# Three rearrangements in an audio tower's attention loop: band transposes, h transposes, layer norms

### What does this kernel compute?

```python
def reference(x, tok_W, ..., fc1_w, fc1_b, fc2_w, fc2_b):      # x: 8 x 750 x 80, fp32
    # token layer: 5 frames side by side (746 tokens x 400) into C = 128 channels, relu, batch norm
    y = relu(einsum('blk,ok->blo', windows(x), tok_W) + tok_b)
    h = (y - mean(y, (0, 1))) * rsqrt(var(y, (0, 1)) + EPS) * gamma + beta
    # attention of the layer norm on itself, no projections
    z = layernorm(h)
    h = h + softmax(z @ z.T, -1) @ z
    # feed-forward on the low band of a Haar transform of the second layer norm
    n = layernorm(h)
    ll, lh, hl, hh = haar_dwt2(n)
    ll_new = gelu(interp(ll, 128) @ fc1_w.T + fc1_b) @ fc2_w.T + fc2_b
    return h + haar_idwt2(ll_new, lh, hl, hh)
```

### What was edited?

The transposes of the band of batch b - 2 stand behind the first scores of batch b; its copy to SBUF stands behind the first exponential. The transposes of `h` are split into four after the third tile of scores and two after the fourth. The two layer norms are finished in calls of their own, six columns each, the second layer norm's first. ScalarE does half of `second_norm` before it splits z and half after. In the last batch the band of batch 6 is still transposed within attention(7). The diff, cut to its core:

```diff
-            for turn in range(B + 1):
-                lo, hi = NT if turn == 0 else 0, 2 * NT if turn < B - 1 else NT
-                pool.wait_ge(ln_step, LN_STEPS * turn + 5)
-                pool.tensor_tensor(ln_rstd[:, lo:hi], ln_var[:, lo:hi], minus_half[:, 0:hi - lo], ALU.pow)\
-                    .then_inc(rstd_ok, 1)
+            for b in range(B + 1):
+                if b > 0:
+                    pool.wait_ge(ln2_step, LN_STEPS * (b - 1) + 5)
+                    pool.tensor_tensor(ln_rstd[:, 0:NT], ln_var[:, 0:NT], minus_half[:, 0:NT], ALU.pow)\
+                        .then_inc(rstd2_ok, 1)
+                if b < B - 1:
+                    pool.wait_ge(ln1_step, LN_STEPS * b + 5)
+                    pool.tensor_tensor(ln_rstd[:, NT:], ln_var[:, NT:], minus_half[:, 0:NT], ALU.pow)\
+                        .then_inc(rstd1_ok, 1)
...
+            H_SPLIT = 4
+
+            def transpose_h(b, lo, hi):
+                if lo == 0:
+                    pe.wait_ge(h_ch_ok, b + NB)
+                    pe.wait_ge(h_ok, b)
+                    if not (isinstance(b, int) and b < 3):
+                        pe.wait_ge(ll_t_ok, b - 1)
+                for i in range(lo, hi):
                     at = tile_cols(i)
                     last = nc.tensor.transpose(h_ps[:, i, :], h_ch[:, at:at + P], ident)
                 last.then_inc(h_tr, 1)
 
             def transpose_ll(b, dst):
                 pe.wait_ge(ll_lo_ok, b + 1)
+                if dst is ll_ps and not (isinstance(b, int) and b == B - 2):
+                    pe.wait_ge(h_ok, b + 3)
...
                 scores(b, 0)
+                if not (isinstance(b, int) and b < 2):
+                    transpose_ll(b - 2, ll_ps)
                 scores(b, 1)
+                scores(b, 2)
                 if not last:
-                    transpose_h(b + 1)
-                for i in range(2, NT):
-                    scores(b, i)
+                    transpose_h(b + 1, 0, H_SPLIT)
+                scores(b, 3)
+                if not last:
+                    transpose_h(b + 1, H_SPLIT, NT)
+                scores(b, 4)
+                scores(b, 5)
                 attend(b, u, 0)
                 attend(b, u, 1)
                 if last:
...
                     hidden(0)
                 attend(b, u, 2)
                 if last:
+                    pe.wait_ge(ll_t_ok, b)
                     transpose_ll(b - 1, ll_ps)
                 attend(b, u, 3)
                 if last:
                     hidden(1)
                 attend(b, u, 4)
-                if not (first or last):
-                    pe.wait_ge(h_ok, b + 2)
-                    transpose_ll(b - 1, ll_ps)
                 attend(b, u, 5)
 
             start_attention()
             attention(0, 0, first=True)
-            with pe.Fori(0, B // 2 - 1) as i:
+            attention(1, 1)
+            with pe.Fori(1, B // 2 - 1) as i:
+                attention(2 * i, 0)
                 attention(2 * i + 1, 1)
-                attention(2 * i + 2, 0)
+            attention(B - 2, 0)
...
-                    act.wait_ge(h_tr, b - 1)
+                    act.wait_ge(h_tr, 2 * b - 2)
...
-            def second_norm(b):
-
-                act.wait_ge(off_ok, b + 1)
-                act.wait_ge(r_ok, b + 1)
-                for i in range(NT):
+            def second_norm(b, lo=0, hi=NT):
+
+                if lo == 0:
+                    act.wait_ge(off_ok, b + 1)
+                    act.wait_ge(r_ok, b + 1)
+                for i in range(lo, hi):
                     last = nc.scalar.activation(n[:, i, :], h2[:, i, :], ACT.Identity,
                                                 bias=ln_off[:, i:i + 1], scale=ln_rstd[:, i:i + 1])
-                last.then_inc(n_ok, 1)
+                if hi == NT:
+                    last.then_inc(n_ok, 1)
...
                     exponentials(b, i)
+                    if i == 0 and not (isinstance(b, int) and b < 2):
+                        copy_ll(b - 2, ll_ps)
+                if not first:
+                    second_norm(b - 1, 0, NB)
                 if not last:
                     split_hi(b + 1, 1 - u, 0)
                     split_hi(b + 1, 1 - u, 1)
                 if not first:
-                    second_norm(b - 1)
+                    second_norm(b - 1, NB, NT)
                 if not last:
                     copy_h(b + 1, 1 - u)
                 if not last and not (isinstance(b, int) and b == B - 2):
                     normalise_channels(b + 2)
                 if last:
                     gelu(0, 0)
-                if not first:
                     copy_ll(b - 1, ll_ps)
-                if last:
                     gelu(1, 1)
...
-            def first_stats(b, u):
-                dve.wait_ge(h_tr, b)
-                for i in range(NT):
-                    last = nc.vector.bn_stats(ln[:, NT + i, :], h_ps[:, i, :])
-                last.then_inc(st2_ok, 1)
-
-            def layer_norms(lo, hi, turn, stats):
-
-
-                at = LN_STEPS * turn
-                dve.wait_ge(st2_ok, stats)
-                nc.vector.tensor_tensor(ln_dif[:, lo:hi], ln[:, lo:hi, 1], ln[:, lo:hi, 4], ALU.subtract)\
-                  .then_inc(ln_step, 1)
-                nc.vector.tensor_tensor(ln_sum[:, lo:hi, :], ln[:, lo:hi, 1:3], ln[:, lo:hi, 4:6], ALU.add)\
-                  .then_inc(ln_step, 1)
-                dve.wait_ge(ln_step, at + 2)
-                nc.vector.scalar_tensor_tensor(ln_sq[:, lo:hi], ln_dif[:, lo:hi], 0.25, ln_dif[:, lo:hi],
-                                               ALU.mult, ALU.mult).then_inc(ln_step, 1)
-                nc.vector.tensor_scalar(ln_y[:, lo:hi], ln_sum[:, lo:hi, 1], 1.0 / C, EPS, ALU.mult, ALU.add)\
-                  .then_inc(ln_step, 1)
-                dve.wait_ge(ln_step, at + 4)
-                nc.vector.tensor_tensor(ln_var[:, lo:hi], ln_y[:, lo:hi], ln_sq[:, lo:hi], ALU.add).then_inc(ln_step, 1)
-                nc.vector.tensor_scalar(ln_mean[:, lo:hi], ln_sum[:, lo:hi, 0], 0.5, None, ALU.mult)\
-                  .then_inc(ln_step, 1)
-                dve.wait_ge(ln_step, at + 6)
-                dve.wait_ge(rstd_ok, turn + 1)
-
-            def second_offsets():
-
+            def first_stats(b):
+                for lo, hi in ((0, 4), (4, NT)):
+                    dve.wait_ge(h_tr, 2 * b - 1 if lo == 0 else 2 * b)
+                    for i in range(lo, hi):
+                        last = nc.vector.bn_stats(ln[:, NT + i, :], h_ps[:, i, :])
+                last.then_inc(st1_ok, 1)
+
+            def moments(lo, turn, stats, step):
+
+
+                cols, at = slice(lo, lo + NT), LN_STEPS * turn
+                dve.wait_ge(stats, turn + 1)
+                nc.vector.tensor_tensor(ln_dif[:, cols], ln[:, cols, 1], ln[:, cols, 4], ALU.subtract)\
+                  .then_inc(step, 1)
+                nc.vector.tensor_tensor(ln_sum[:, cols, :], ln[:, cols, 1:3], ln[:, cols, 4:6], ALU.add)\
+                  .then_inc(step, 1)
+                dve.wait_ge(step, at + 2)
+                nc.vector.scalar_tensor_tensor(ln_sq[:, cols], ln_dif[:, cols], 0.25, ln_dif[:, cols],
+                                               ALU.mult, ALU.mult).then_inc(step, 1)
+                nc.vector.tensor_scalar(ln_y[:, cols], ln_sum[:, cols, 1], 1.0 / C, EPS, ALU.mult, ALU.add)\
+                  .then_inc(step, 1)
+                dve.wait_ge(step, at + 4)
+                nc.vector.tensor_tensor(ln_var[:, cols], ln_y[:, cols], ln_sq[:, cols], ALU.add).then_inc(step, 1)
+                nc.vector.tensor_scalar(ln_mean[:, cols], ln_sum[:, cols, 0], 0.5, None, ALU.mult).then_inc(step, 1)
+                dve.wait_ge(step, at + 6)
+
+            def second_moments(b):
+                moments(0, b, st2_ok, ln2_step)
+
+            def first_moments(b):
+                moments(NT, b - 1, st1_ok, ln1_step)
+
+            def second_offsets(b):
+
+                dve.wait_ge(rstd2_ok, b + 1)
                 nc.vector.scalar_tensor_tensor(ln_off[:, :], ln_mean[:, 0:NT], -1.0, ln_rstd[:, 0:NT],
                                                ALU.mult, ALU.mult).then_inc(off_ok, 1)
...
+                dve.wait_ge(rstd1_ok, b)
...
             def attention(b, u, first=False, last=False):
                 if not first:
                     add_attention(b - 1, 1 - u)
+                    second_moments(b - 1)
                 if not last:
-                    first_stats(b + 1, 1 - u)
-                layer_norms(NT if first else 0, NT if last else 2 * NT, b, 2 * b + 1 if not last else 2 * B - 2)
+                    first_stats(b + 1)
+                    first_moments(b + 1)
                 if not first:
-                    second_offsets()
+                    second_offsets(b - 1)
                 if not last:
                     first_norm(b + 1, 1 - u)
                 if not first:
                     band(b - 1)
-                if not first:
                     residual(b - 1)
...
```

(15 more changed lines are left out.)

### What did one profiled run look like?

One profiled execution on the slowest core, in us unless ns is written; L12 is line 12 of the kernel. 1 busy time (PEld: TensorE's weight loads), 2 busy tenths in 40 slices (PEclk: granted clock), 3 DMA queues, 4 the chain that ended last, 5 costly groups with the idle time before them and its releaser, 6 DMA issues.

```text
span 211.9 us, 4084 instructions
## 1 busy us (share of the span) xinstructions
PE 199.2 (94%) x1384; PEld 161.6 (76%) x1384; DVE 127.4 (60%) x426; ACT 123.5 (58%) x216; POOL 22.6 (11%) x37
## 2 busy tenths in 40 slices
PE   7999999989899998998998998998998999999991
PEld 3899999965479788787778778778778679857651
DVE  1454333448373756946956956956956806369893
ACT  2453344336773468568468478478476598279530
POOL 2000000013220040040040040040040010020000
PEclk9999999999999999999999999999999999999999
DMA  5554420000003003003003003003003000004346
GB/s 151 118 136 86 107 63 0 0 0 2 2 3 74 0 3 74 0 5 74 0 0 76 0 0 74 0 0 74 0 0 74 0 5 0 0 3 144 103 130 202
DMA packets 26212, 9.44 MB, mean 45 GB/s; under 512 B 19128, under 2 KB 26136, under 8 KB 26200
## 3 DMA queue, kind: packets, MB, share of 16 engines
q1 hardware_dynamic: 25510, 8.64, 17.4%
q10 hardware_dynamic: 690, 0.65, 0.9%
HBM read 3.48 MB, written 3.06 MB: 31 GB/s over the span
## 4 chain that ended last, share of the span: by engine, by line
PE 58%; DVE 20%; ACT 8%; POOL 7%; issue 5%; DVEq 0%; ACTq 0%
PE bank L394 16%; PE bank L519 12%; ACT n L725 7%; POOL ln_rstd L337 6%; DVE z L961 5%; PE bank L551 4%; PE bank L502 4%; PE bank L503 4%; PE bank L504 4%; DVE ln L911 3%; PE bank L538 2%; PE bank L347 2%; PE bank L539 2%; PE bank L474 2%; PE bank L481 2%
## 5 line engine op out<-in xcount | busy, mean ns | idle before, releaser
L519 PE MATMUL bank<-z,e 128*128 128x129 f32 (+1 forms) x576 | 68.1, 276 | 0.0
L519 PEld LDWEIGHTS bank<-z,e 128*128 128x128 f32 (+1 forms) x576 | 66.8, 190 | 0.9
L711 ACT ACTIVATE e<-bank,shift_c 128x746 f32<-128x746 f32 x48 | 42.4, 883 | 25.6 <-PE bank L504 24.1
L503 PE MATMUL bank<-zt 128*128 128x373 f16 x96 | 30.9, 322 | 0.1
L504 PE MATMUL bank<-zt 128*128 128x373 f16 x96 | 30.9, 322 | 0.0
L502 PE MATMUL bank<-zt 128*128 128x373 f16 x94 | 30.4, 323 | 0.2
L337 POOL TENSOR_TENSOR ln_rstd<-ln_var,minus_half 128x12 f32<-128x12 f32 (+1 forms) x9 | 17.6, 1955 | 114.2 <-DVE ln_mean L930 114.2
L758 ACT ACTIVATE g<-bank,fc_bias 128x374 f32<-128x374 f32 x32 | 15.7, 574 | 10.9 <-PE bank L539 10.9
L669 ACT ACTIVATE y<-bank,bias_c 128x373 f32 (+1 forms) x16 | 9.2, 573 | 20.0 <-PE bank L394 20.0
L725 ACT ACTIVATE n<-h,ln_off,ln_rstd 128x128 f32<-128x128 f32 x48 | 19.2, 481 | 0.0
L837 DVE BATCH_NORM_STATS2 bn<-y (+1 forms) x16 | 8.8, 549 | 17.1 <-ACT y L669 17.1
(11 more groups left out here) (138 smaller groups left out, 291.8 us busy)
## 6 DMA issues: line engine op xcount, KB each, us to landing
out<-r SPq DMA_DIRECT2D x7, 256.0 KB
xin<-in_x SPq DMA_DIRECT2D x8, 160.0 KB
out<-r SPq DMA_DIRECT2D x7, 117.0 KB
xin<-in_x SPq DMA_DIRECT2D x8, 74.4 KB
xin<-in_x SPq DMA_DIRECT2D x16, 32.0 KB
fc_rows<-in_L_ffn_fc_w SPq DMA_DIRECT2D x1, 256.0 KB, 3.1
out<-r ACTq DMA_DIRECT2D x1, 256.0 KB
xin<-in_x SPq DMA_DIRECT2D x8, 29.2 KB
```

The costliest lines, as they stand in the source:

```text
L503: nc.tensor.matmul(dst, w_hi_z, zt[:, par, 1, 0:NP], start=False, stop=False)
L519: last = nc.tensor.matmul(o_ps[:, par, j * (C + 1):(j + 1) * (C + 1)], e[0:rows, k, tile_cols(i):tile_cols(i) + P], z[zu][0:rows, k, :], s ...
L711: nc.scalar.activation(e[:, i, 0:T].rearrange("p (a n) -> p a n", a=2), s_ps[:, i % 2, :, 0:NP], ACT.Exp, bias=shift_c[:, :]).then_inc(e_o ...
```

### How fast was the old version?

| what | value |
|---|---|
| time, median of 3 (lowest to highest) | 214.35 us (213.4 to 214.54) |
| the profiled execution: its time / its span | 213.66 us / 211.9 us |
| busy of the span: PE, PEld, DVE, ACT, POOL | 94%, 76%, 60%, 58%, 11% |
| granted TensorE clock, every stretch | 1.00 |
| attention stage: first and last start of a score matmul | 54.7 and 171.7 us |
| one batch, 85.70 to 102.00 us: length, PE busy | 16.30, 15.22 us |
| next batch, 102.00 to 117.90 us: length, PE busy | 15.90, 15.20 us |
| waits for an exponential ahead of the fifth and sixth score tile, in each batch | 0.40 and 0.20 us |
| ScalarE, `second_norm` of one batch, six tiles | 2.40 us |
| PE waits for the band (L481), 55 to 170 us | 4.7 us in all, 6 times, longest 1.1 us |

### Faster or slower?

Faster: a run takes 3.4% less time than it did.

The kernel with the change takes 206.71 us (median of 4 runs, 206.47 to 207.64); the kernel before, 214.44 us (213.4 to 214.63) over the same runs. The ratio of their means is 0.966, 95% interval 0.961 to 0.970. The profiled execution took 206.69 us with a span of 204.8 us; that of the kernel before took 213.66 us, near the low end of its times, with a span of 211.9 us. So the two profiles show 7.0 of the 7.7 us between the medians. The granted clock is 1.00 throughout the attention stage in both.

A forecast was written before the change was run, and what follows sets the result against it. TensorE bounds the attention loop, zt close behind: floor 16.1 - 0.8 - 0.6 = 14.7 us a batch, 14.9 expected. Six batches give 7 us, batch 0 0.2: 214.35 - 7.2 is about 207.2 us, between 205.3 and 210.5.

The forecast's parts named there:

- The band's transposes move to where the band has long been ready, so 4.7 us go: TensorE's waits at the band's transposes, 4.7 us over six batches (0.8 a batch), should go with the new place.
- Most of the 0.6 us for exponentials goes too: TensorE's idle 0.40 and 0.20 us ahead of the last two score tiles should mostly go with later, split h transposes.
- zt lands as late as TensorE's floor: Second path in the attention loop: zt lands about 14.6 us after the first score, against TensorE's floor of about 14.7.
- The half norm and the later statistics delay z in full: Strongest way to a slower kernel: zt lands at 16.7 us, seven batches cost 4 us more, 218.5 us; slower 0.03.
- Batch 0 and the tail: Batch 0 has no band wait and gives 0.2 us; the tail gives nothing.

### Why was the prediction right, and two of its terms were not?

**The main cause.** TensorE no longer waits for the band of the batch before. The third part of the change does this by itself and gives four fifths of the gain: the two layer norms are finished apart, with half of the second norm ahead of the split of z. With this part alone, both sets of transposes at their old places, the kernel took 208.15 us instead of 214.25, a ratio of 0.9715 where the whole change has 0.9657. The batch went from 16.0 to 15.05 us, and the band was ready 0.8 us before TensorE came for it. The whole stage from the first score of batch 0 to that of batch 7 shrank by 7.15 us: 5.80 by this part and the other 1.35 by the two moves on top of it.

What in this part counts was not tried at the old places of the transposes. The traces give an estimate. With the part alone, the second norm ended 10.8 us after the batch's first score instead of 12.3. Its second half started 0.3 us earlier than the whole had, because z came earlier, and it took 1.25 us instead of 2.40. So 1.15 of the 1.5 us come from the half that is already done. That half can be done early because its own power ended 4.7 us after the first score; the joined power had ended at 7.2, just ahead of z.

**"The band's transposes move to where the band has long been ready, so 4.7 us go."** The wait went, but the credit was misplaced and the size too small. The move alone, with h and the norms as before, took 210.82 us. It takes the band wait away, and the transposes of h, which use the same PSUM bank, then wait 0.33 us a batch for the band's copy. With the whole change but the band at its old place the kernel took 208.25 us: the wait stayed away without the move. What was taken away was worth about 5.8 us, not 4.7. The profile reckons a wait from the modelled end of the last matmul, which overlaps the next: in the batch from 101.87 us it gives 0.67 us. The 60 products of `attend` ahead of the wait started at 108.42 us, and at their pitch of 0.113 us the transposes were due at 115.22; they started at 116.08, which is 0.86 us late.

**"Most of the 0.6 us for exponentials goes too."** The profile before shows 0.40 and 0.20 us of waiting for an exponential ahead of the fifth and sixth score tile. This term was mis-sized: the gain was 0.2 us a batch, 1.35 us in all, where 0.6 us in six batches would be 3.6. The 0.40 and 0.20 us were idle times of the weight loads. The products tell it, in the timeline of the kernel before:

```profile
106.16 0.32 PE L504 MATMUL bank<-zt 128*128 128x373 f16 x1
106.51 0.33 PE L502 MATMUL bank<-zt 128*128 128x373 f16 x1
...
107.31 0.32 PE L504 MATMUL bank<-zt 128*128 128x373 f16 x1
107.47 0.32 PE L502 MATMUL bank<-zt 128*128 128x373 f16 x1
```

Their pitch is 0.16 us. At the first of the two waits the gap is 0.35 us, so 0.19 us is lost; at the second nothing is. The Trainium skill, "TensorE: Matmul & The Clock Gate", section "Step-by-step: what each phase is for", says that TensorE can pull a weight load ahead of matmuls in flight, for one when it goes to the background weight buffer, so that the next weights load while a product runs. The trace agrees: in a steady stream each load starts about 0.16 us before its product, and a load that comes late eats that lead first. Loads usually stand 0.06 us apart, so one that shows 0.40 us of idle time is 0.34 us late; less the lead of 0.16, that is the 0.19 us lost, up to rounding.

The prediction gave this gain to the later transposes of h alone, but it took both moves. With the norms apart and neither move the kernel took 208.15 us; with the transposes of h moved as well, 208.25, and the wait for an exponential only turned up ahead of the third score tile instead of the fifth; with the band moved instead, 209.60, since h then waited for the band's copy; with both, 206.71. The band's transposes between the first two score tiles and those of h behind the third and fourth together leave no product late. The move of h without any other part was not run.

**Luck in the sum.** The two errors nearly cancel. About 1.4 us a batch were expected from the two waits; the band wait gave about 1.0 and the exponentials 0.2, 1.2 in all, which is the 1.2 that the prediction was left with after it had taken 14.9 us for a batch because of zt. 207.2 us was forecast and 206.71 measured, so part of that agreement is luck. Two smaller points: a batch was said to take 16.30 and 15.90 us in turn, and the six with a band took 15.91 to 16.04 us but for the one of 16.30, 16.02 us on average; and no working was given for the ends of the range, 205.3 and 210.5.

**"zt lands as late as TensorE's floor."** The split z was forecast to land in `zt` 14.6 us after the first score, as late as TensorE is through with its own 14.7 us of work. This held: that work is 14.83 us. Later transposes of h put the statistics 1.4 us later (1.5 forecast), and z is split 10.9 us after the first score instead of 10.6, mainly because the power on six columns takes 1.32 us instead of 2.27. With both moves and the norms joined, the kernel took 212.49 us, and TensorE waited for zt, up to 0.9 us in a batch. From the last split piece to the first score it took 3.9 us there; added to the end of the split in the kernel after (110.05 us) that estimates 113.95 us, and the first score started at 114.01. So zt is on TensorE's heels. The prediction had the landing 14.0 us after the first score in the kernel before; by the 3.78 us that it took from the last split piece to the landing with the norms joined, it was 14.4 there, and 14.7 in the kernel after, where 14.6 was forecast.

The parts don't add up (3.2 us for the band moved alone, 6.1 for the norms apart alone, 7.7 for the whole) for two reasons: the first two take away the same wait, and each move brings a wait of its own until the other parts are there.

**"The half norm and the later statistics delay z in full."** This was the way to a loss, with zt 16.7 us after the first score. It didn't come about: the next first score came after 14.87 us. The half norm fits while ScalarE waits for z: it ends at 108.05 us, with z's first half ready at about 107.9. Taking it back cost: with the second norm whole behind the split, the kernel took 208.96 us. The half ahead (1.25 us of ScalarE) ends n that much earlier, and with it the band, the residual and the next batch's statistics, all in order on VectorE. Without it the statistics of h ended 6.4 us after the first score instead of 5.5, and TensorE waited up to 0.7 us for zt.

**Batch 0 and the tail.** Batch 0 took 15.00 us before and 14.99 after (0.2 was forecast as gain). It has no band to transpose between its first two score tiles, and the traces show the loss moved and not gone: 0.19 us ahead of the fifth tile before (products at 59.23 and 59.58 us), 0.19 us ahead of the third after (56.60 and 56.95). The tail from batch 7's first score was 46.13 us and became 46.25; the granted clock there was 1.00 and 0.98.

### What carries over to other kernels?

When an engine waits for a result that always comes just too late, shorten the chain that makes the result and move its consumer as two separate trials; here the shorter chain alone gave four fifths of the gain. Size a TensorE wait from the starts of its matmuls and their pitch, not from the idle time of the weight loads or from modelled ends. When a wait is removed, ask which path ends next. Here three lay within 1 us of TensorE's own pace: the band (0.86 us late), its bank handed on to h (0.33 us late once the band had moved), and zt (0.4 us ahead of a batch of 14.8 us). So moves that looked free were worth little or cost something until the others were in place: moving the transposes of h cost 1.7 us with the norms joined and gained 2.9 us with them apart, the band moved in both.

### What did the runs show of the hardware that was not expected?

The power on GpSimd took 1.32 us on 128x6 and 2.27 us on 128x12: six more columns cost 0.95 us. On a straight line through these two points (an estimate) that is 0.16 us a column and about 0.37 us besides. Joining two of them saves only that 0.37 us of GpSimd's time and makes the earlier one wait for the other's input: the power for the second norm started 4.9 us after the batch's first score when joined and 3.4 us when apart, and took 2.27 instead of 1.32 us.

A pair of transposing DMAs from one queue, each 2.8 us to landing, gave a full zt 3.78 us after the last piece of its input was written, 0.98 us of it before the second DMA began (0.54 us on the issuing queue and 0.44 us of issue).
